# The low parts of the cached values move from GpSimd to VectorE

### What is the reference?

```python
q = jnp.einsum('bsd,ed->bse', x, Wq).reshape(bsz, seqlen, HQ, D)      # 32 heads of 128
k = jnp.einsum('bsd,ed->bse', x, Wk).reshape(bsz, seqlen, HK, D)      # 8 heads of 128
v = jnp.einsum('bsd,ed->bse', x, Wv).reshape(bsz, seqlen, HK, D)
...
kc = k_cache[block_table].reshape(bsz, L, HK, D)                      # 512 cached keys
vc = v_cache[block_table].reshape(bsz, L, HK, D)
...
scores = jnp.einsum('bqhd,bkhd->bhqk', q, k_all) * SCALE
scores = jnp.where(valid[:, None, None, :], scores, -1e+30)
probs = jax.nn.softmax(scores, axis=-1)
o = jnp.einsum('bhqk,bkhd->bqhd', probs, v_all)
return jnp.einsum('bse,de->bsd', o.reshape(bsz, seqlen, HQ * D), Wo)
```

### What does the change do?

GpSimd no longer makes `v_l`, the low parts of the cached values. VectorE makes them with the same subtraction and the same waits. In `half_even` it stands ahead of the low part of the third tile of transposed probabilities, in `half_odd` also ahead of the third, and once before the first step.

```diff
 # GpSimd
-            def low_v(m, par, s):
-                pool.wait_ge(vc_high, 2 * m + s + 1)
-                wait(pool, pv_done, KT * (2 * m + s - 1))
-                pool.tensor_tensor(v_l[s][:], vc[par][:, :, s * DH:(s + 1) * DH], v_h[s][:].bitcast(F32), ALU.subtract
-                                   ).then_inc(vc_low, 1)
...
             low_k(0, 0, 1)
-            low_v(0, 0, 0)
             sine_q(0, 0, 1)
...
                 if v:
-                    low_v(*v)
                     scale_probs(j, 1, 0)
...
                     scale_probs(j, 0, 3)
-                    low_v(*v)
 # VectorE
+            def low_v(m, par, s):
+                dve.wait_ge(vc_high, 2 * m + s + 1)
+                wait(dve, pv_done, KT * (2 * m + s - 1))
+                dve.tensor_tensor(v_l[s][:], vc[par][:, :, s * DH:(s + 1) * DH], v_h[s][:].bitcast(F32), ALU.subtract
+                                  ).then_inc(vc_low, 1)
...
             low_x3(NB - 1)
+            low_v(0, 0, 0)
             mask_scores(0, 0, 0, 0, 2)
...
                     sum_k(queries[0])
+                if scores:
+                    low_v(scores[1], scores[2], 1)
                 low_probs(i, 0, 2)
...
                 for u, c in splits(phase, 1)[0]:
                     split_piece(u, c, blk)
+                if scores:
+                    low_v(scores[1], scores[2], 0)
                 low_probs(i, 1, 2)
```

### Where does the old version spend its time?

How to read it: one execution, slowest core, us unless ns; L and a number is a source line. 1 busy time by engine, 2 the same in 40 slices (tenths; PEclk the granted TensorE clock), 3 DMA queues, 4 the chain that set the end, 5 groups by cost and what they waited for, 6 DMA issues and landing times. The chain is left out here.

```text
span 1427.6 us, 31765 instructions
## 1 busy us (share of the span) xinstructions
PE 1392.3 (98%) x7416; PEld 1173.2 (82%) x7416; DVE 973.3 (68%) x2066; ACT 857.3 (60%) x2189; POOL 618.6 (43%) x782
## 2 busy tenths in 40 slices
PE   7999999997999999999999999999999999999997
PEld 6778889985888888888888788788887888888885
DVE  3754455586766767877766687877676877767674
ACT  2232244356666667776666577766666777666664
POOL 2000000014555556555555465555555655555552
PEclk9999999998999999999999999999999999999999
DMA  5551215443222223331222243222222332222210
GB/s 168 170 177 59 75 49 172 158 171 96 52 53 61 64 54 113 110 88 53 56 55 59 54 142 82 82 53 56 55 53 83 113 115 53 55 69 55 54 55 15
DMA packets 132731, 119.66 MB, mean 84 GB/s; under 512 B 87081, under 2 KB 112810, under 8 KB 129658
## 3 DMA queue, kind: packets, MB, share of 16 engines
q1 hardware_dynamic: 119882, 80.24, 20.2%
q0 software_dynamic: 7408, 31.63, 7.0%
q10 hardware_dynamic: 5312, 6.29, 1.3%
HBM read 109.70 MB, written 12.71 MB: 86 GB/s over the span
## 5 line engine op out<-in xcount | busy, mean ns | idle before, releaser
L1348 ACT CAST pt_h<-ps 128x512 fp32r<-128x512 f32 x320 | 184.5, 587 | 227.6 <-PE ps L1005 224.7
L629 POOL TENSOR_SCALAR prob<-prob,rden 128x640 f32<-128x640 f32 x256 | 212.1, 834 | 243.8 <-DVE rden L1834 243.7
L1840 DVE TENSOR_TENSOR pt_l<-ps,pt_h 128x512 fp32r<-128x512 f32 x320 | 217.2, 687 | 135.4 <-ACT pt_h L1348 134.9
L1342 ACT ACTIVATE prob<-ps,negmax 128x640 f32<-128x640 f32 x256 | 205.5, 804 | 63.2 <-DVE negmax L1829 61.2
L1829 DVE CUSTOM_DVE_ANT_0 ps<-ps,mask,rs_q 128x640 f32<-128x640 f32 x256 | 226.5, 885 | 23.6 <-PE ps L989 21.1
L1005 PE MATMUL ps<-ident,prob 128*128 128x128 f32 x1280 | 184.2, 275 | 0.0
L1005 PEld LDWEIGHTS ps<-ident,prob 128*128 128x128 f32 x1280 | 155.8, 142 | 25.7 <-POOL prob L629 0.6
L732 PE MATMUL ps<-w_h,x_hl 128*128 128x512 f32 x384 | 159.0, 414 | 2.3 <-DVE w_l L1758 1.5
L734 PE MATMUL ps<-w_h,x_hl 128*128 128x512 f32 x384 | 150.9, 393 | 0.0
L733 PE MATMUL ps<-w_l,x_hl 128*128 128x512 f32 x384 | 150.2, 391 | 0.0
L598 POOL TENSOR_SCALAR ms<-ss_k 128x2 f32<-128x2 f32 x32 | 6.3, 196 | 287.5 <-ACT junk L1296 273.9
(11 more groups left out here) (257 smaller groups left out, 3357.5 us busy)
## 6 DMA issues: line engine op xcount, KB each, us to landing
kc<-in_k_cache SPq DMA_DIRECT2D x512, 32.0 KB, 1.8
vc<-in_v_cache SPq DMA_DIRECT2D x512, 32.0 KB, 1.7
x_hl<-x_scratch POOLq DMA_DIRECT2D x30, 512.0 KB, 3.8
w_raw<-in_w SPq DMA_DIRECT2D x8, 1024.0 KB, 4.9
turn<-turn_scratch SPq DMA_DIRECT2D x31, 256.0 KB, 2.7
w_raw<-in_wq POOLq DMA_DIRECT2D x6, 1024.0 KB, 5.9
w_raw<-in_wo POOLq DMA_DIRECT2D x6, 1024.0 KB, 5.5
w_gu<-in_w_gu SPq DMA_DIRECT2D x11, 512.0 KB, 3.6
```

The lines of the kernel that those rows point to most:

```text
L629: pool.tensor_scalar(prob[s][:, h], prob[s][:, h], rden[:, s, h:h + 1], 1.0, ALU.mult, ALU.mult).then_inc(prob_ready, 1)
L1342: act_e.activation(prob[s][:, h], s_ps[:, h % 2, 0:KEYS], ACT.Exp, bias=negmax[:, s, h:h + 1], scale=-1.0, accum_out=den[:, s, h:h + 1]).t ...
L1348: act_e.copy(pt_h[(s + t) % 2][:], ps[:, PT[t % 2]]).then_inc(pt_high, 1)
L1840: dve.tensor_tensor(pt_l[x][:], ps[:, PT[t % 2]], pt_h[x][:].bitcast(F32), ALU.subtract).then_inc(pt_low, 1)
```

### What were the times without the change?

| what | value |
|---|---|
| median of 3 runs | 1427.67 us (1427.16 to 1427.92) |
| the profiled execution's own time | 1429.27 us |
| its span in the profile | 1427.6 us |
| TensorE matmul busy (PE) | 1392.3 us, 98% |
| VectorE busy (DVE) | 973.3 us, 68% |
| ScalarE busy (ACT) | 857.3 us, 60% |
| GpSimd busy (POOL) | 618.6 us, 43% |
| mean granted TensorE clock | 0.995 |

### What did the forecast say?

The prediction took TensorE to bound the kernel where the change acts. It summed 1427.7 + 0.6 (start) + 0.7 (weight-splitting halves) = 1429.0 us, with a range from 1426.8 to 1431.8 us.

### Did it help?

The kernel now needs 1.0% more time.

The kernel became slower by 15.0 us: 1442.64 us (median of 4 runs, 1441.98 to 1442.99) against 1427.68 us, a ratio of 1.0104 with a 95% interval from 1.009 to 1.0118. The profiled execution after took 1441.98 us and its span is 1440.3 us; the one before took 1429.27 us, which lies 1.6 us above its median, so the two traces differ by only 12.7 us.

A forecast was written before the change was run, and what follows sets the result against it.

The forecast's parts named there:

- Where the change acts: Between 340 and 1400 us TensorE is all but gapless; GpSimd's subtraction is off the path, removing it gives TensorE nothing.
- Ordinary halves: In an ordinary even half, 1.26 us of slack for 0.6 us of subtraction; odd halves look alike; nothing expected.
- The price of one subtraction: A 128x512 subtraction from SBUF takes VectorE 0.68 us, about 0.60 us from start to start in a row.
- The start: The first subtraction, between 331.69 and 332.30 us, lands ahead of work ending TensorE's 3.47 us wait: plus 0.6 us.
- The weight-splitting halves: Where VectorE also splits weights it has no idle time; half-microsecond waits can grow: 0.7 us on all together.
- The slower way that it named: Two weight-splitting halves per block, 8 x 0.6 = 4.8 us; with the start about 1433 us; slower by over 0.2%: 0.14.
- The last even half of attention: The last even half has idle time enough for the added subtraction: 0 us.

### Why was the prediction wrong?

**The main cause.** Some of the added subtractions stand in VectorE's queue in the steps around the turn of a block, in which it also makes the low parts of the next weights and has little idle time: at the first turn it was busy 76 to 87% of such halves, against 70% of ordinary ones. There each pushes the low parts of the probabilities back, and TensorE waits for those, 9.2 us from 340 us on against 3.3 us. With GpSimd keeping `v_l` in just these steps and at the start, the kernel took 1430.15 us against 1427.36 us before, so about 12.2 of the 15.0 us come from there. The loss has two parts. One is VectorE's serial work: added subtractions of the same size with an operand in PSUM, nearly in the same places, cost 9.9 us, and in their trace the halves at the turns became 6.7 us longer. The other is the meeting with GpSimd: after the change itself the same halves became 11.9 us longer, and putting the subtraction ahead of the reciprocal that starts GpSimd's scaling took the kernel to 1434.7 us, 7.6 of the 15.0 us back. Loads too came earlier in that kernel, so the share of the meeting is known only roughly (5.2 us by these halves, 7.6 us by the times). (In both sums a stall of 2.0 us that no engine caused is taken out of the trace before.)

**Where the change acts: right.** The prediction said that GpSimd's subtraction was off the path and that taking it away gives nothing. GpSimd's busy time fell from 618.6 to 539.4 us and nothing became faster.

**Ordinary halves: right, with luck.** It counted 1.26 us of slack in an even half against 0.6 us. In even halves the subtraction mostly took 1.20 us, and the slack just held that too: ordinary halves stayed at 15.61 and 18.01 us.

**The price of one subtraction: wrong.** It took 0.68 us from a subtraction that ran alone. The same operation standing behind a GpSimd instruction that reads SBUF took 1.20 us. The trace of before had a sign of this: VectorE's `mask`, another operation, took 0.34 us in ordinary halves and 1.23 us beside GpSimd's `part_s` at the turns. The Trainium skill states the rule, in "SBUF — State Buffer", section "SBUF: two separate sides": a VectorE instruction with two SBUF inputs and a GpSimd instruction that reads SBUF need the same pair of ports, and whichever starts first holds it throughout while the other blocks. These traces agree: `v_l` took 1.20 us behind the scaling and ended 0.54 us after it, while a subtraction with one operand in PSUM took 0.68 us in the same place. GpSimd waits in its turn: its `k_l` took 1.72 us, not 1.29 us, behind a weight piece.

**The start: mis-sized.** It predicted 0.6 us. The subtraction took 1.10 us there, again beside a scaling, and TensorE's wait for `q_l` grew from 3.47 to 4.49 us, by 1.0 us; up to the end of the first half 1.2 us were lost.

**The weight-splitting halves: the step that failed.** The prediction put 0.7 us on all of them together, as growth of the half-microsecond waits that TensorE already had there. In the traces they cost 9.9 us (4.61, 3.76 and 1.51 us at the three turns; 11.9 us with the stall of 2.0 us taken out of the trace before). It had itself noted that VectorE has no idle time there, and gave no reason for so small a fraction. The waits pointed to the wrong cost as well:

- Only three halves at the turns had such a wait, the first even one of each new block, 0.50 us. Work that was merely serial hardly showed there: 16.56 us before, 16.56 us with the subtraction ahead of the reciprocal, 16.70 us with the one in PSUM. The wait hung on GpSimd: VectorE's `mask`, behind the added work, ended 0.15 us after GpSimd's `part_s` in each case, however late it started. After the change these halves did become 1.68, 0.59 and 1.68 us longer; in the first and the last the delay pushed a weight piece into `part_s` (three pieces took 3.00 us instead of 1.88).
- The other halves at the turns had no such wait. They became 0.10 to 0.95 us longer, four or five at each turn, and mostly by as much with the added subtraction in PSUM. In the even half of a block's last step, about 0.95 us longer, a new wait of 0.50 us came up.

The slower way that it named, 8 halves of 0.6 us or 4.8 us, had part of the mechanism, that added work shows where VectorE has no room for it. It was still too small: 17 halves became longer, by 0.10 to 1.68 us each, and it had no term for the meeting with GpSimd.

**The last even half of attention: right.** The prediction put no cost there; it took 12.90 us against 12.88 us.

**What stays open.** Two kernels that left all weight-splitting steps and the start to GpSimd were slower than the kernel before by 2.8 us between medians (1.7 and 2.4 us by the measured ratios). Late loads of cached values are not the whole reason: without any wait for them the 2.8 us stayed. Their ordinary and weight-splitting halves are as long as before, but their traces hardly hold the difference: one is of an execution of 1428.26 us, 1.9 us below that kernel's median, and the other is longer than the trace before only behind attention's last half, by 1.5 us, where TensorE's granted clock was 0.53 instead of 1.00 after an idle time of 1.40 us that both have. A stall of 2.0 us on TensorE that no engine released stands at one turn or another in some of the traces, the one before included. Whether these kernels meet the lower clock or the stall more often was not tried. Also open are 1.5 us that the trace after had lost before attention began, and the part of the turns' cost that the named waits do not cover.

### What carries over to other kernels?

Price an addition to an engine by stretches: most of the kernel can absorb it while a few crowded stretches do not, and each of those recurs. Here 21 of 64 added instructions carried about 12.2 of 15.0 us. A short wait of the bottleneck does not tell by itself what more work will cost: follow it back. Where it hung on a third engine, 0.6 us of serial work cost 0.15 us or nothing; where no wait stood, but the engine had no room, up to 0.95 us. When an instruction moves from one engine to another, price it beside what the neighbour runs at that moment, not alone; on this pair of engines, try a VectorE instruction with two SBUF inputs ahead of the one that releases GpSimd, or give it an operand in PSUM.

### What did the runs show of the hardware beyond this?

Moving the last reader of a buffer moved the loads into it. In even halves `v_l` came some 4 us later, and the 32 loads of the next cached keys and values, which one queue issues in pairs 1.73 us apart, started later with it. ScalarE then waited for keys, 48.8 us in 26 waits of up to 3.9 us, where the view of before names no such wait:

```profile
ACT k_h L1345 <- DMA kc<-in_k_cache: 48.8, 26, 3.9
```

TensorE felt next to nothing of that: the longest such wait of a trace (3.91 us after the change, 3.95 us with GpSimd keeping `v_l` at the turns) went with a half that was 0.6 us longer, and in the trace after waits of up to 3.29 us went with none. With the subtraction ahead of the reciprocal, one half at a turn was 0.5 us longer than its like at the other two, with a wait of 2.69 us. An idle time of tens of microseconds that appears on an engine off the path is no cause yet.
